# Spline coefficients made in the attention stage, layer norm and turns moved into the scan's stage

### What is the reference?

```python
x = x + xattn(layernorm(x), ctx, ...)           # block 1
x = x + ffn(layernorm(x), gate_cp, up_cp, down_cp)   # block 2
x = x + ssm(ctx, z=layernorm(x), ...)           # block 3: scan over 512 positions, 16 states
x = x + moe(layernorm(x), ...)                  # block 4: 8 of 32 experts

def spline_reconstruct(cp, out_size, in_size):  # one cubic between neighbouring control points
    idx, f = grid(len(cp), out_size * in_size)
    p0, p1, p2, p3 = cp[idx]
    w = 0.5 * (2*p1 + (p2-p0)*f + (2*p0-5*p1+4*p2-p3)*f**2 + (3*p1-p0-3*p2+p3)*f**3)
    return w.reshape(out_size, in_size)

def ffn(h, gate_cp, up_cp, down_cp):            # 512 -> 2048 -> 512
    gate, up = h @ gate_w.T, h @ up_w.T
    return (silu(gate) * up) @ down_w.T
```

### What was edited?

The coefficients are made in `block_a`: GpSimd's queue loads table, taps, `select` and `powers` at the head, each of the four turns makes a quarter of the columns (three products on GpSimd, three matmuls, three copies, three subtractions at the end of the turn) and stores it to `coef_d`. `block_b0` is gone. In `block_b` the first loads are the coefficients and masks of group 0, tiles 0 to 3 are normalized and turned around the first six units, tiles 4 to 15 in the first two pairs of chunks and steps of the scan; the normalization moves from VectorE to ScalarE. Loads of `dtv` and of the coefficients of down move from the sync engine's queue to ScalarE's. The tiles of the layer norm lie in `Wd[1]` and `inter[2]` until these are first used.

```diff
-        block_a(nc, a, X, ident, negA, bank, dt_d, dtu_d, y0_d, bc_d, passed)
         with ExitStack() as s:
+            powers = s.enter_context(nc.sbuf_tensor("powers", [NSEL, KC, 2, P], F32R))
+            block_a(nc, a, X, ident, negA, bank, powers, coef_d, dt_d, dtu_d, y0_d, bc_d, passed)
             hT_hi, hT_lo = (s.enter_context(nc.sbuf_tensor(f"hT_{h}", [P, KC, NB * L], F32R)) for h in ("hi", "lo"))
             coef = s.enter_context(nc.sbuf_tensor("coef", [NSEL, D], F32R))
-            powers = s.enter_context(nc.sbuf_tensor("powers", [NSEL, KC, 2, P], F32R))
-            block_b0(nc, a, X, ident, bank, hT_hi, hT_lo, coef, powers, coef_d)
-            block_b(nc, a, X, negA, bank, hT_hi, hT_lo, coef, powers, coef_d, dt_d, dtu_d, bc_d, y0_d, y1_d, passed, joined)
+            block_b(nc, a, X, ident, negA, bank, hT_hi, hT_lo, coef, powers, coef_d, dt_d, dtu_d, bc_d, y0_d, y1_d, passed, joined)
...
@@ block_a: sync
+                sp.wait_ge(c_lo, b * 3 + 3)
+                sp.dma_start(coef_d[:, :, ds(b * L, L)], coef[:, :, :].bitcast(F32)).then_inc(coef_out, 16)
             sp.wait_ge(stored, NB * 64)
+            sp.wait_ge(coef_out, NB * 16)
...
@@ block_a: tensor
+                pe.wait_ge(c_lo, b * 3)
                 for e in range(KC):
+                pe.wait_ge(r_done, b * 3 + 3)
+                for n in range(3):
+                    pe.matmul(bank[2 + n][0:NSEL, :], select[:, :], taps[:, n, ds(b * L, L)], start=True, stop=True).then_inc(c_ps, 1)
                 pe.wait_ge(x1_done, b * 4 + 4)
...
@@ block_a: scalar
+                act.wait_ge(coef_out, b * 16)
+                for n in range(3):
+                    act.wait_ge(c_ps, b * 3 + n + 1)
+                    act.activation(coef[:, n, :], bank[2 + n][0:NSEL, :], ACT.Copy).then_inc(c_hi, 1)
+            act.wait_ge(ld_r, 16 * 15)
+            act.activation(powers[:, :, :, :], raw_pw[:, :, :, :], ACT.Copy).then_inc(pw_done, 1)
...
@@ block_a: vector
+                for n in range(3):
+                    v.wait_ge(c_hi, b * 3 + n + 1)
+                    v.tensor_tensor(coef[LOW, n, :], bank[2 + n][LOW, :], coef[LOW, n, :], ALU.subtract).then_inc(c_lo, 1)
...
@@ block_a: gpsimd
+            g.wait_ge(ld_ctx, 16)
+            g.dma_start(table[:, :], a["table"]).then_inc(ld_r, 16)
+            for n, name in enumerate(("gate", "up", "down")):
+                for q in range(4):
+                    g.dma_start(taps[q:P:4, n, :], a["taps_" + name]).then_inc(ld_r, 16)
+            g.dma_start(select[:, :], a["select"]).then_inc(ld_r, 16)
+            g.dma_start(raw_pw[:, :, :, :], a["powers"]).then_inc(ld_r, 16)
+            by_fours = table[:, :].rearrange("p (h f) -> p f h", f=4)
+            g.wait_ge(ld_r, 16 * 15)
             with g.Fori(0, NB) as b:
+                for n in range(3):
+                    t = taps[:, n, ds(b * L, L)]
+                    cubic = table[:, ds(b * L, L)] if n < 2 else by_fours[:, ds(b, 1), :].rearrange("p o h -> p (o h)")
+                    g.tensor_tensor(t, t, cubic, ALU.mult).then_inc(r_done, 1)
                 g.wait_ge(sp_ln, b)
...
-def block_b0(nc, a, X, ident, bank, hT_hi, hT_lo, coef_now, powers, coef_d):
...
@@ block_b: tiles, sync
+        xn = [Wd[1][:, i, :] for i in range(2)]
+        st, mv = (inter[2][:, n:n + w].rearrange("p (t s) -> p t s", t=NT) for n, w in ((0, 6 * NT), (6 * NT, 2 * NT)))
+        rstd, shift = (inter[2][:, n * NT:(n + 1) * NT] for n in (8, 9))
+        FIRST, REST = range(LT), range(LT, NT)
...
+            load_gate_up(0)
+            load_masks(0)
             for c in range(KC):
                 load_dtu(0, c)
             load_row(0)
             for c in range(KC):
-                load_dtv(0, c)
-            load_masks(0)
+                load_dtv(c)
             load_row(1)
             load_row(2)
-            sp.wait_ge(b_ps, 4)
-            load_down(0)
...
-                if drives and n == NS - 1 and b < NB - 1:
-                    for c in range(KC):
-                        sp.wait_ge(dA_done, s * KC + c + 1)
-                        load_dtv(b + 1, c)
...
-                if drives and s % 8 == 6 and group < 2 * NB:
-                    sp.wait_ge(b_ps, unit_job[(s // 2 - 1, 1)][0] + 1)
-                    load_down(group)
...
@@ block_b: tensor
+            def turn(t):
+                pe.wait_ge(xn_done, t + 1)
+                if t >= 2:
+                    pe.wait_ge(hT_done, t - 1)
+                for k in range(KC):
+                    mm = pe.transpose(Yb[t % 2][:, k * P:(k + 1) * P], xn[t % 2][:, k * P:(k + 1) * P], ident[:, :])
+                mm.then_inc(tr, 1)
+
             for unit in range(NU):
                 weights(unit, unit, 0)
+            for t in FIRST:
+                turn(t)
             for jj in range(NB * NJ):
                 if jj % 4 == 0:
                     last = NU if jj == 0 else unit_job[(jj - 1, 1)][0] + 1
                     pe.wait_ge(used, last)
+                if jj < NB:
+                    pe.wait_ge(hT_done, LT * (jj + 1))
                 gate_up(jj, 0)
+                if jj == 1:
+                    for t in range(2 * LT, NT):
+                        turn(t)
+                    pe.wait_ge(hT_done, NT)
...
+                if jj == 0:
+                    for t in range(LT, 2 * LT):
+                        turn(t)
             down(NB * NJ - 1)
...
@@ block_b: scalar
+            def load_dtv(b, c):
+                act.wait_ge(dA_done, KC * (NS * b - 1) + c + 1)
+                act.dma_start(dtv[:, c, :], dt_d[b, :, c, :]).then_inc(ld_dtv[c], 16)
+
+            def load_down(g):
+                act.dma_start(coef[:, :].bitcast(F32), coef_d[:, 2, g // 2 * D:(g // 2 + 1) * D]).then_inc(ld_coef, 16)
+
+            def unit_first(n, unit, g):
+                buf = g % 2
                 if unit < 4:
                     act.wait_ge(blended, blends_ahead(n) + 1)
                     act.activation(w_unit(unit, buf, 0), A_[n % 2][:, :], ACT.Copy).then_inc(first_done, 1)
+                    if unit == 3:
+                        load_down(g)
...
+            def ln_root(tiles, n):
+                act.wait_ge(stats, 5 * n + 3)
+                q = slice(tiles[0], tiles[-1] + 1)
+                act.activation(rstd[:, q], rstd[:, q], ACT.Sqrt).then_inc(root, 1)
+
+            def turn_hi(t):
+                act.wait_ge(tr, t + 1)
+                act.activation(hT_hi[:, :, t * P:(t + 1) * P], Yb[t % 2][:, :].rearrange("p (k l) -> p k l", k=KC), ACT.Copy).then_inc(hT_first, 1)
+
+            def normal(t):
+                act.activation(xn[t % 2], X[:, t, :], ACT.Identity, bias=shift[:, t:t + 1], scale=rstd[:, t:t + 1]).then_inc(xn_done, 1)
+
+            ln_root(FIRST, 0)
             for unit in range(NU):
+                if unit == 2:
+                    act.wait_ge(stats, 5)
+                    normal(0)
+                    normal(1)
                 unit_first(unit, unit, 0)
-            decay(0, 0)
-            decay(0, 1)
-            for jj in range(NB * NJ):
+            for t in FIRST:
+                turn_hi(t)
+                if t + 2 < LT:
+                    normal(t + 2)
+            for c in range(KC):
+                decay(0, c)
+            silu(0, 0)
+            ln_root(REST, 1)
+            decay(1, 0)
+            act.wait_ge(stats, 10)
+            normal(4)
+            normal(5)
+            for t in range(4, 8):
+                if t == 7:
+                    decay(1, 1)
+                turn_hi(t)
+                normal(t + 2)
+            decay(1, 2)
+            decay(1, 3)
+            for t in range(8, NT):
+                turn_hi(t)
+                if t + 2 < NT:
+                    normal(t + 2)
+            decay(2, 0)
+            decay(2, 1)
+            silu(0, 1)
+            for jj in range(1, NB * NJ):
                 decay(2 * jj, 2)
                 decay(2 * jj, 3)
                 silu(jj, 0)
                 unit_and_decay(jj, 0, 2 * jj + 1, 0)
                 for c in range(1, KC):
                     decay(2 * jj + 1, c)
+                    if jj % NJ == NJ - 1 and jj < NB * NJ - 1:
+                        load_dtv(jj // NJ + 1, c - 1)
+                if jj % NJ == NJ - 1 and jj < NB * NJ - 1:
+                    load_dtv(jj // NJ + 1, KC - 1)
                 if jj < NB * NJ - 1:
                     unit_and_decay(jj, 1, 2 * jj + 2, 0)
...
@@ block_b: vector
+            def ln_sums(tiles, n):
+                for t in tiles:
+                    i = v.bn_stats(st[:, t, :], X[:, t, :])
+                i.then_inc(stats, 1)
+                v.wait_ge(stats, 5 * n + 1)
+                for t in tiles:
+                    i = v.bn_aggr(mv[:, t, :], st[:, t, :])
+                i.then_inc(stats, 1)
+                v.wait_ge(stats, 5 * n + 2)
+                q = slice(tiles[0], tiles[-1] + 1)
+                v.tensor_scalar(rstd[:, q], mv[:, q, 1], EPS, None, ALU.add).then_inc(stats, 1)
+
```

(94 more changed lines are left out.)

### What does the profiler show before the change?

The page is one execution under the profiler, slowest core; times in us unless marked ns, Lnnn a source line. Parts: engine busy times, 40 slices in busy tenths (PEclk is TensorE's granted clock), DMA queues, the critical chain, the costliest instruction groups (busy, mean ns, idle before and its releaser), DMA issues. The chain is left out here.

```text
span 1805.4 us, 26389 instructions
## 1 busy us (share of the span) xinstructions
PE 1524.4 (84%) x6484; PEld 1093.9 (61%) x6485; DVE 1139.9 (63%) x2055; ACT 907.0 (50%) x1355; POOL 1160.9 (64%) x635
## 2 busy tenths in 40 slices
PE   4888735699998989889898264699999999999996
PEld 2334313466665656556575153488888888888885
DVE  3565574577675867667675757766655665665653
ACT  3345413556565666556564464545444444444542
POOL 0221140699999999999999023266766666677664
PEclk9878866799998999999999565599999999999998
DMA  3220142477878898888768722288888888888875
GB/s 128 83 83 13 71 173 83 113 170 168 202 172 167 167 209 181 166 172 205 172 144 164 248 97 85 61 182 197 197 195 194 194 186 193 191 190 197 192 139 100
DMA packets 101896, 281.87 MB, mean 156 GB/s; under 512 B 13825, under 2 KB 16290, under 8 KB 90386
## 3 DMA queue, kind: packets, MB, share of 16 engines
q0 software_dynamic: 42656, 150.93, 42.5%
q1 hardware_dynamic: 59186, 130.30, 23.8%
HBM read 151.73 MB, written 133.46 MB: 158 GB/s over the span
## 5 line engine op out<-in xcount | busy, mean ns | idle before, releaser
L862 POOL TENSOR_TENSOR B_E<-B_dtu,B_BC 128x512 f32<-128x512 f32 (+3 forms) x121 | 360.5, 3517 | 49.3 <-DMA B_BC<-bc_d 48.3
L868 POOL TENSOR_TENSOR B_E<-B_E,B_BC 128x2048 f32<-128x2048 f32 x64 | 366.1, 5720 | 21.1 <-DVE B_E L811 20.8
L811 DVE TENSOR_TENSOR_SCAN B_E<-bank,B_E 128x512 f32<-128x512 f32 x256 | 304.3, 1210 | 78.1 <-POOL B_E L862 55.4
L1706 POOL DMA_INDIRECT out_x<-D_y,D_rows x144 | 266.5, 1851 | 85.3 <-issue 48.8
L746 ACT ACTIVATE bank<-B_dtv,negA 128x512 f32<-128x512 f32 x256 | 173.7, 689 | 174.9 <-DVE B_E L811 161.6
L702 PE MATMUL bank<-B_Wd,B_inter 128*128 128x512 f32 x512 | 238.0, 616 | 11.3 <-DVE X L805 9.6
L1671 POOL DMA_INDIRECT D_rows<-rows_d,D_source x144 | 147.6, 1025 | 125.0 <-DMA out_x<-D_y,D_rows 60.4
L1485 PE MATMUL bank<-W_gu_hi,D_xT_hi 128*128 x580 | 210.8, 363 | 1.0 <-ACT D_xT_hi L1544 0.9
L1486 PE MATMUL bank<-W_gu_lo,D_xT_hi 128*128 x580 | 196.4, 339 | 0.0
L1594 DVE SCALAR_TENSOR_TENSOR D_inner<-D_sil,D_rows,bank 128x128 f32<-128x128 f32 x145 | 50.2, 346 | 205.8 <-ACT D_sil L1548 198.2
L1548 ACT ACTIVATE D_sil<-bank 128x192 f32<-128x192 f32 x145 | 48.0, 331 | 261.2 <-PE bank L1491 261.2
(11 more groups left out here) (280 smaller groups left out, 3407.3 us busy)
## 6 DMA issues: line engine op xcount, KB each, us to landing
y_d<-B_E POOLq DMA_DIRECT2D x64, 1024.0 KB, 10.9
B_BC<-bc_d SPq DMA_DIRECT2D x128, 256.0 KB, 5.0
W_raw_gu<-in_wgu SPq DMA_DIRECT2D x64, 384.0 KB
W_raw_d<-in_wd SPq DMA_DIRECT2D x64, 256.0 KB
rows_d<-C_row SPq DMA_DIRECT2D x4, 1090.0 KB, 4.9
X<-in_x SPq DMA_DIRECT2D x4, 1024.0 KB, 9.0
dt_d<-A_dtv SPq DMA_DIRECT2D x4, 1024.0 KB, 3.9
y_d<-A_du SPq DMA_DIRECT2D x4, 1024.0 KB, 6.0
```

The lines of the kernel that those rows point to most:

```text
L811: v.tensor_tensor_scan(E[:, s % NR, c, :], dA[m % 2][:, :], E[:, s % NR, c, :], 0.0, ALU.mult, ALU.add).then_inc(s_done, 1)
L862: g.tensor_tensor(E[:, s % NR, c:end, :], dtu[:, at:at + end - c, :], spread(BC[op % NBC][:, :], end - c), ALU.mult).then_inc(dbu_done, 1)
L868: g.tensor_tensor(E[:, s % NR, :, :], E[:, s % NR, :, :], spread(BC[op % NBC][:, :], KC), ALU.mult).then_inc(prod_done, 1)
L1706: g.indirect_dma_start(a["out"], bass.IndirectOffsetOnAxis(ap=rows[i][:, ROW - 1:ROW].bitcast(U32), axis=0), ysb[:, i, :], None, compute_o ...
```

### What were the times without the change?

| | before |
|---|---|
| median of 3 runs | 1802.89 us (1800.13 to 1810.19) |
| the profiled execution's own time | 1807.59 us |
| its span | 1805.4 us, mean granted clock 0.905 |
| TensorE busy | 1524.4 us (84%) |
| VectorE busy | 1139.9 us (63%) |
| ScalarE busy | 907.0 us (50%) |
| GpSimd busy | 1160.9 us (64%) |

### What did the forecast say?

Until the first scans a chain through one short stage and a head binds, with no engine full; then GpSimd sets the pace. Head -45, attention +20, batch changes some -2 us: -27, giving 1776 us, range 1760 to 1796.

### Faster or slower?

Change in run time: -1.6%.

| | before | after |
|---|---|---|
| median | 1805.1 us (4 runs, 1800.13 to 1810.19) | 1779.03 us (4 runs, 1773.19 to 1780.06) |
| ratio to before | | 0.9837, 95% interval 0.9813 to 0.9861 |
| the profiled execution's own time | 1807.59 us | 1778.58 us |
| its span | 1805.4 us | 1776.8 us |
| TensorE, VectorE busy | 1524.4, 1139.9 us | 1522.9, 1122.2 us |

A forecast was written before the change was run, and what follows sets the result against it.

The forecast's parts named there:

- the gain ahead of the scan: From attention's end to the fourth scan: 97 us before, less 29 to that scan and 23 of GpSimd halt, saves 45 us.
- Attention longer by 20 us: In attention's four turns: late context load, about 4 us of added work and 1 us of store traffic each, 20 us lost.
- GpSimd's fifteen loads hold the first turn's softplus by 25 us: In attention's first turn: a 25 us delay, one term of the slower case of some 1828 us; chance of slower 0.06.
- 25 us to the first scan, 29 to the fourth: After attention: masks and coefficients land first, but four tiles must be turned, so 25 us to first scan, 29 to fourth.
- GpSimd stands still for 23 us in the mixed turns: First two pairs of the scan: statistics and low halves, about 8 us each, plus waits per tile halt GpSimd 23 us.
- About 2 us less at the batch changes, as dtv's loads leave the queue of the rows: At the scan's batch changes: dtv's loads no longer share the rows' queue, saving some 2 us.

### Why was the prediction right, and where it was not?

The forecast of 1776 us, with a range of 1760 to 1796, met a measured 1779.03 us. As a saving it said 27 us, where the two traces show 28.6 and the medians 26.1. That it came so close is in part luck: set against the traces, the gain ahead of the scan was 6.9 us smaller than forecast and attention's loss 2.1 us larger, while the scan gave 7.9 us more than forecast and the stages behind it another 2.6 that were not in the sum.

**The main cause of the measured outcome.** Making the spline coefficients inside attention took their loads, products, sums and stores out of the path ahead of the scan. With the layer norm and the turns left in a stage of their own, the stretch from the end of attention to GpSimd's third second-product (the second of its two products in a step of the scan) fell from 116.7 to 80.3 us; 30.8 of these 36.4 us are that stage, which takes 36.9 us without the coefficients and took 67.6 with them. Mixing layer norm and turns into the scan added only 1.7 us more, to 78.6. Attention paid 22.1 us for it. The second cause lies inside the scan: the load of the coefficients of down (the third weight matrix of the feed-forward net) no longer stands in the sync engine's program behind the loads of the scan's rows, which wait for GpSimd, and the 61 steps from the third second-product to the last one went from 623.5 to 613.5 us. With this load alone put back, the same steps took 630.3 us, against 614.7 for the same kernel with the load moved, and the total rose by 13.7 us (12 by the ratios to the kernel before): without the move of this one load about half of the gain is gone.

**Attention longer by 20 us: right, 22.1.** The prediction said that the sync engine waits for the last low part of the coefficients before it asks for the next turn's context, 5 us in each of four turns. The end of attention moved from 242.9 to 265.0, and the load of the context went out 6.4 to 6.5 us behind the store of dtu where it had been 0.9. With the context asked for ahead of the coefficients' store, and nothing else changed there, attention ended at 247.7: 17.3 of the 22.1 us were this order, over three turns. The fourth turn has no context to ask for; the 4.8 us left are the coefficients' last store, for which the stage's end waits. The danger that was named here, that GpSimd's fifteen loads hold the first turn's softplus by 25 us, did not come: its pass on GpSimd began at 54.17 us, and at 53.75 before.

**25 us to the first scan, 29 to the fourth: right.** The first scan started 25.3 us after the end of attention, and the product that waits for the fourth came 30.0 us after it. The four turned tiles took the place of the late masks, as forecast: in the kernel with the turns apart, where the masks come early and no tile is turned there, that product came 24.1 us after the first load; before, with late masks, it was 29.5.

**GpSimd stands still for 23 us in the mixed turns: right in kind, too small.** It stood for 15.22 and 13.75 us, 29.0 together, so the head gave 38.1 us and not 45. The prediction counted VectorE's added work and some waits for each tile, but not the order on TensorE: 24 matmuls of the second pair stand ahead of the last eight turns, and VectorE waits 7.1 us for them. With these turns put first the second halt was 6.78 us instead of 13.75, the head 7.1 us shorter and the time 5.8 us less. Of the first halt no run changes anything; its trace has the statistics of twelve tiles on VectorE from 297.06 to 305.4 us, ScalarE waiting 8.9 us for them, and the next step's first scan behind both at 307.77.

**About 2 us less at the batch changes, as dtv's loads leave the queue of the rows: wrong.** This is the step that failed. The scan gave 10 us, and not by dtv: with dtv's loads put back the 61 steps took 614.4 us, the same as without (614.7). It was the other load that left the same queue, that of down's coefficients, which the prediction's sum left out. Before, TensorE waited 36.0 us for it in seven loads, and through ScalarE and VectorE GpSimd waited 9.1 us. With this load moved alone in the kernel before, the 61 steps went from 623.5 to 614.8 us. Both waits stand in the trace of before; the prediction looked only at the head.

The Trainium skill, on the page "DMA: Bandwidth & Descriptors", section "Issuing engines are not separate DMA queues", says that transfers started by different engines run on the same 16 DMA engines, and that starting them elsewhere saves only the time on the sequencer. By this rule alone, moving eight loads of 0.43 us each, as the timeline has them, would be worth 3.4 us, an estimate. The runs show 8.7 us in the old kernel and 15.6 in the new one. Here the measurement decides. The load's median landing time changed little, 8.6 us from the old queue and 6.7 from the new. What was saved is above all the wait that stood ahead of the load in the sync engine's program: in the trace of before, at one of the places that halted GpSimd, its buffer was free at 542.6 and it was issued at 550.95.

**Not settled.** The same late load cost 8.7 us with the old head and 15.6 with the new one, and the two pairs of kernels also differ in the queue of dtv's loads. TensorE waited about as long for it (36.0 and 41.7 us), but GpSimd was held seven times, for 18.2 us, and not three times, for 9.1. Why is open; that TensorE runs closer behind GpSimd with the new head is a guess that no run isolates. Nor is it shown why the part behind the scan is 2.6 us shorter in the changed kernel; nothing of the change acts there.

### What carries over to other kernels?

Work that is moved out of a stage of its own into another stage is worth the path it leaves, less what the new place adds to the loop there; here 36 us were won ahead of the scan and 22 given back in attention, and 17 of these 22 only because a store that waits for late results was put ahead of the load that the next turn waits for. Look in every in-order queue for a transfer whose operand is ready but that stands behind waits of another kind: moving one such load was worth 8.7 us in the old kernel and 15.6 in the new one, a third to a half of the whole change. Overlap that is bought by putting foreign work into a pipeline's start counts only where the pacing engine keeps going: the layer norm mixed into the scan hid 1.7 us of a stage of 37.

### What did the runs show of the hardware?

Register arithmetic ahead of semaphore waits is not free in a loop that TensorE fills. With three register values masked (two ahead of waits on TensorE, one on VectorE, not separated by any run) the last stages, 144 tiles with TensorE busy for 395 of 400 us, grew by 15.2 us in the changed kernel, about 0.1 us for each tile, and by 9.1 us in the kernel before, which had down's load moved in the same run. TensorE's groups from 1300 to 1700 us show it as two fewer tiles in the same time, some 8.7 us at 4.35 each (92 of L1586 after, 90 with the masks); half of that appears as 4.5 us of idle time, with no releaser, ahead of the first matmul that follows one of the waits (L1538). After, and then with the masks only:

```profile
L1538 PE MATMUL bank<-W_gu_hi,D_xT_hi 128*128 x368 | 133.1, 362 | 0.0
...
L1586 PE MATMUL bank<-W_d_hi,D_iT_hi 128*128 x92 | 44.0, 478 | 0.0
```

```profile
L1538 PE MATMUL bank<-W_gu_hi,D_xT_hi 128*128 x361 | 130.6, 362 | 4.5
...
L1586 PE MATMUL bank<-W_d_hi,D_iT_hi 128*128 x90 | 43.0, 478 | 0.0
```

The same 192 KB load took 2.6 us from issue to landing at the head of the kernel before and up to 11.0 us inside the scan, where the DMA engines are busy 0.81 of the time from 345 to 985 us (median of its eight loads 8.6, and 6.7 after the move).

The durations of GpSimd's rows do not give its pace. In the scan of the kernel before those of the second product grow from 4.8 to 7.4 us over steps 3 to 14 while most steps stay at 9.6 to 9.7 us, as the rows overlap: here the product of 6.21 us ends after the next one has started.

```profile
539.65 6.21 POOL L868 TENSOR_TENSOR B_E<-B_E,B_BC 128x2048 f32<-128x2048 f32 x1
544.18 6.37 POOL L862 TENSOR_TENSOR B_E<-B_dtu,B_BC 128x512 f32<-128x512 f32 x2
```

The group's mean of the second product rose from 5720 to 6120 ns with the change, and the 61 steps got 10 us shorter: the starts are to be read, not the means.
